# A new order of steps for a fused attention and expert kernel

**Trace summary.** One profiled execution on the slowest core, in us unless ns is written; L12 is line 12 of the kernel. 1 busy time (PEld: TensorE's weight loads), 2 busy tenths in 40 slices (PEclk: granted clock), 3 DMA queues, 4 the chain that ended last, 5 costly groups with the idle time before them and its releaser, 6 DMA issues.

```text
span 270.8 us, 5443 instructions; the slowest of 8 cores (262.4 to 270.8 us)
## 1 busy us (share of the span) xinstructions
PE 249.7 (92%) x1976; PEld 182.5 (67%) x1976; DVE 190.8 (70%) x439; ACT 126.2 (47%) x245; POOL 79.6 (29%) x95
## 2 busy tenths in 40 slices
PE   6399999999899998899998999898999999999995
PEld 2168898888585866664564245543468999999994
DVE  1317827677867895789696967889588789695471
ACT  1035265353453735464585554556573245353430
POOL 8340000300110110011827586955652113250000
PEclk9959999999999999999799999999999999999999
DMA  5980896636794886895906960000000001010101
GB/s 72 286 288 13 179 204 147 138 68 142 165 202 105 179 187 156 222 233 115 243 2 175 213 140 2 0 1 2 1 2 0 0 4 39 1 41 0 41 0 39
DMA packets 16650, 27.40 MB, mean 101 GB/s; under 512 B 3323, under 2 KB 7025, under 8 KB 16625
## 3 DMA queue, kind: packets, MB, share of 16 engines
q1 hardware_dynamic: 16097, 26.95, 41.9%
q10 hardware_dynamic: 528, 0.11, 0.2%
HBM read 7.79 MB, written 1.05 MB: 33 GB/s over the span
## 4 chain that ended last, share of the span: by engine, by line
PE 64%; DVE 13%; SPq 8%; DMA 6%; issue 4%; ACT 3%; ACTq 0%; DVEq 0%
PE gen L1035 19%; PE gen L1295 10%; SPq L531 8%; PE st L1130 6%; PE o L1163 6%; DVE mx L839 6%; DMA late<-winT 4%; PE gen L1097 4%; PE sum L1163 3%; PE st L1035 3%; PE gen L1228 3%; DMA stacked<-pack 2%; PE st L1295 1%; DVE pack L831 1%; ACT probs L733 1%
## 5 line engine op out<-in xcount | busy, mean ns | idle before, releaser
L839 DVE TENSOR_REDUCE mx<-gen 128x1 f32<-128x512 f32 (+3 forms) x110 | 67.4, 673 | 20.8 <-PE gen L1097 20.7
L733 ACT ACTIVATE probs<-st 128x512 f32<-128x512 f32 (+2 forms) x112 | 60.6, 579 | 40.7 <-PE st L1130 34.7
L1130 PE MATMUL st<-stacked 97*128 97x512 f32 (+3 forms) x184 | 46.3, 348 | 5.4 <-ACT probs L733 3.8
L1130 PEld LDWEIGHTS st<-stacked 97*128 97x128 f32 x184 | 27.5, 190 | 23.8 <-issue 10.3
L628 POOL TENSOR_TENSOR xt_lo<-o_n,xt_hi 128x512 fp32r<-128x512 f32 (+2 forms) x12 | 14.3, 1188 | 85.7 <-ACT xt_hi L741 85.7
L1295 PE MATMUL gen<-late 128*128 128x256 f32 x126 | 30.1, 380 | 0.0
L643 POOL TENSOR_TENSOR late<-probs 128x512 f32<-128x512 f32 x18 | 22.8, 1288 | 18.7 <-ACT probs L733 12.0
L1163 PE MATMUL o<-probs,v_sb 128*32 128x512 f32 (+4 forms) x368 | 28.0, 418 | 0.0
L1295 PEld LDWEIGHTS gen<-late 128*128 128x128 f32 x126 | 22.7, 190 | 2.4
L996 DVE SCALAR_TENSOR_TENSOR th<-th,late 128x256 f32<-128x256 f32 x36 | 15.9, 441 | 9.4 <-ACT th L784 9.3
L662 POOL TENSOR_TENSOR cw<-sp,half 128x16 f32<-128x16 f32 x4 | 12.0, 2996 | 23.1 <-DVE sp L987 23.1
(11 more groups left out here) (203 smaller groups left out, 519.2 us busy)
## 6 DMA issues: line engine op xcount, KB each, us to landing
stacked<-pack SPq DMA_DIRECT2D x120, 128.0 KB, 2.5
late<-winT SPq DMA_DIRECT2D x3, 768.0 KB, 11.2
stacked<-pack SPq DMA_DIRECT2D x24, 96.0 KB, 2.3
late<-w SPq DMA_DIRECT2D x6, 384.0 KB, 4.4
late<-x SPq DMA_DIRECT2D x2, 512.0 KB, 4.5
out<-late SPq DMA_DIRECT2D x4, 256.0 KB, 2.1
late<-woutT SPq DMA_DIRECT2D x3, 256.0 KB, 11.1
probs<-x SPq DMA_DIRECT2D x2, 256.0 KB, 6.2
```

Source lines behind the costliest of these rows:

```text
L733: ac.activation(queries(probs[:, (k - 1) % 2, g * BANK:(g + 1) * BANK]), queries(st[:, g % 2 * BANK:(g % 2 + 1) * BANK]), ACT.Exp, scale=S ...
L839: ve.tensor_reduce(mx[:, slot(number(l, u, hg)), t0:t0 + n], bk[:, 0:n * lev.width].rearrange("p (t k) -> p t k", k=lev.width), AX_X, ALU. ...
L1130: last = te.matmul(st[:, c:c + qv], stacked[0:97, slot(h), 0, g, c0 + kt * P:c0 + (kt + 1) * P], stacked[0:97, slot(h), 1, g, c0:c0 + qv], ...
```

**Old kernel.**

| | before |
|---|---|
| time, median of 3 runs | 269.72 us (269.43 to 270.14) |
| profiled execution | 272.58 us, its span 270.8 us (core 2) |
| spans of the 8 cores | 262.4 to 270.8 us |
| TensorE busy | 249.7 us, 92% |
| VectorE busy | 190.8 us, 70% |
| ScalarE busy | 126.2 us, 47% |
| GpSimd busy | 79.6 us, 29% |

**Computes.**

```python
# per level l of 3 (chunk 128, 256, 512; stride chunk - 64), B=8, L=1024, D=256, 8 heads of 32:
def _mha(x, Win, bin_, Wout, bout):
    q, k, v = split(x @ Win.T + bin_, 3)                 # heads split off
    attn = softmax(einsum('bqhd,bkhd->bhqk', q, k) * dh ** -0.5)
    return einsum('bhqk,bkhd->bqhd', attn, v).reshape(B, T, D) @ Wout.T + bout
outs = [_mha(cur[:, i:min(i + chunk, L)], *params[level]) for i in range(0, L, stride)]
cur = concatenate(outs, axis=1)[:, :L]
...
x = x + attn_levels(layernorm(x))
# then 8 experts, 2 chosen per token, and a shared one, hidden 128, on X = layernorm(x):
activation = sqrt(softplus(einsum('btd,ed->bte', X, routing_W) + expert_bias))
combine = top-2 values of activation at their experts, 0 elsewhere
x = x + silu(X @ sW1 + sb1) @ sW2 + sb2 + sum_e combine_e * (silu(X @ rW1_e + rb1_e) @ rW2_e + rb2_e)
```

**Patch.** Only the string `ORDER` is different. It has the same words, in another order; the functions that read it are unchanged.

```diff
--- before.py
+++ after.py
@@ -120,22 +120,22 @@
 
 
 ORDER = """
-E1.2 E1.1 T0 T1 E1.3 A1 C1.2 C1.1 C1.3 K0 Q0 V00.2 D0.0 G0.0 K1 Q1 D0.1 D0.2 D0.3 B1.0 M0 E1.0 G1.0 R0 C1.0 D1.0 B1.1
-V00.0 B1.2 M1 ST ST K2 R1 ST D1.1 D1.2 ST Q2 V01.0 : G2.0 ; I ST A2 D1.3 ST K3 Q3 D2.0 M2 N ST V01.2 ST D2.1 G3.0 D2.2
-: H I ; N H R2 B2.0 B2.1 C2.2 D3.0 D2.3 B2.2 PO K4 D3.1 Q4 V10.0 D3.2 M3 ST ST D3.3 D4.0 R3 G4.0 ST ST C2.3 : ; G4.1
-ST ST K5 ST ST M4 R4 I Q5 C2.0 C2.1 ST D4.1 : N D4.2 G5.0 H ; ST I D4.3 ST V10.2 ST N ST H D5.0 G5.1 ST ST D5.1 D5.2
-PR K6 M5 Q6 ST ; G6.1 R5 : ; D5.3 ST ST G6.0 : ST I ST N K7 ST Q7 D6.0 D6.1 H D6.2 D6.3 V11.2 D7.0 ST D7.1 M6 ST Z0
-G7.1 ST : R6 : ; ; I L0 D7.2 N H G7.0 ST ST V11.0 K8 M7 Q8 ST ST ST G8.3 ; R7 : D8.0 D7.3 ST Z1 G8.0 ST L1 D8.1 D8.2
-ST V20.0 ST ST G8.1 D8.3 ; ST ST : ST G8.2 X0 I ST Y0 ST ST K9 M8 Q9 N D9.0 R8 D9.1 : : H G9.0 ; ; L2 ST ST ST ST I
-G9.1 N ST ST V20.2 ST H ST G9.2 ; ST ST ; G9.3 Y1 P1 ST X1 ST K10 D9.2 D9.3 K11 ST M9 Q10 ST ; D10.0 : R9 G10.3 ST Y2
-ST Q11 ST ST ST G10.0 ST ST D10.1 : I ; ST N ST ST G10.1 H ST ST ; ; D10.2 ST G10.2 ST ST : ; D10.3 M10 ST R10 G11.3
-ST ST V21.2 ; G11.1 ST : I ST ST X2 X3 N V21.0 ST ST G11.0 H ST ; ST D11.0 ST G11.2 ST O0 ST ST D11.1 a0 O2 n0 D11.2
-ST a1 M11 ST ; ST t0 R11 : ST n1 ST D11.3 l0 p0 ; e0 q0.0 ST ST q0.1 t1 ST ; ST q0.2 ST : I ST ST N l1 ST ST : ; : c0
-H ; d0 e1 ST ST q1.0 b0.0 q1.1 w0.0 ST p1 q1.2 b0.1 ST w0.1 ST w0.2 b0.2 ST w0.3 ST : ; : ; I c1 N b0.3 H w0.4 w0.5
-b0.4 w0.6 y0.00 O4 a2 w0.7 d1 O6 y0.10 w0.8 y0.11 n2 b1.0 w1.0 y0.01 a3 w1.1 t2 b1.1 w1.2 y0.02 l2 n3 e2 p2 y0.12 b1.2
-b1.3 q2.0 q2.1 b1.4 w1.3 w1.4 q2.2 w1.5 w1.6 w1.7 w1.8 y1.00 y1.10 t3 c2 y1.01 y1.11 l3 d2 e3 q3.0 y1.02 b2.0 q3.1 p3
-q3.2 b2.1 w2.0 b2.2 w2.1 w2.2 y1.12 w2.3 b2.3 w2.4 w2.5 w2.6 y2.00 w2.7 c3 b2.4 d3 y2.10 y2.11 b3.0 w2.8 w3.0 y2.01
-y2.02 w3.1 y2.12 b3.1 w3.2 b3.2 b3.3 b3.4 w3.3 w3.4 w3.5 w3.6 y3.10 y3.00 w3.7 w3.8 y3.11 y3.01 y3.02 y3.12
+E1.2 E1.1 T0 T1 E1.3 C1.1 A1 PO C1.3 K0 Q0 K1 C1.2 D0.0 B1.0 V00.2 G0.0 D0.1 Q1 D0.2 E1.0 D0.3 D1.0 M0 B1.1 C1.0 G1.0
+D1.1 R0 V00.0 B1.2 K2 ST ST D1.2 Q2 V01.0 M1 ST ST A2 R1 D1.3 ; G2.0 D2.0 : ST D2.1 I ST K3 Q3 ST M2 N V01.2 D2.2 ST
+G3.0 D2.3 : H D3.0 ; I B2.0 N H C2.2 D3.1 B2.1 R2 B2.2 M3 K4 Q4 C2.3 ST D4.0 ST R3 G4.0 ST D3.2 ST C2.1 D3.3 : D4.1 ;
+G4.1 I ST D4.2 ST C2.0 M4 K5 R4 N Q5 ST ST PR H : G5.0 ; ST D4.3 ST D5.0 Z0 V10.0 ST ST I N G5.1 D5.1 ST H D5.2 ST
+V10.2 K6 M5 Q6 D5.3 ST D6.0 L0 R5 ST D6.1 : G6.1 ; ; : Y0 G6.0 ST I ST K7 ST ST N Q7 ST V11.2 ST M6 ST H G7.1 ST R6 :
+: ; D6.2 D7.0 D7.1 ; I N D6.3 ST G7.0 D7.2 H ST Z1 V11.0 K8 M7 Q8 D7.3 ST ST G8.3 ; D8.0 R7 : ST ST G8.0 ST V20.0 ST
+D8.1 ST G8.1 ST ; D8.2 : ST ST D8.3 G8.2 ST ST X0 I K9 ST ST M8 Q9 : D9.0 R8 : N G9.0 ; ST D9.1 ST ST H G9.1 ; X1 ST I
+ST N V20.2 ST ST H G9.2 ST ST Y1 ; ; ST G9.3 ST ST D9.2 X2 K10 D9.3 Q10 ST M9 ST : ; R9 G10.3 D10.0 ST ST L1 K11 ; ST
+ST X3 G10.0 ST Q11 ST : ST L2 I ST D10.1 ST ST N Y2 D10.2 G10.1 ST ST ; ; ST G10.2 ST ST D11.0 : ST G11.3 ST ST V21.2
+M10 R10 ; G11.1 H ; D11.1 : ST I N ST D10.3 V21.0 ST H G11.0 ST ST ST ; ST G11.2 ST ST O0 D11.2 ST M11 a0 n0 ST ST : ;
+ST ST t0 ST O2 l0 R11 e0 p0 D11.3 ST a1 ; ST ; q0.0 ST q0.1 ST ST : q0.2 ST n1 ST c0 I ST N ST t1 P1 ST ST : ; H l1 ST
+d0 p1 ST : ; e1 b0.0 ST b0.1 q1.0 ST w0.0 ST w0.1 q1.1 q1.2 w0.2 ST ; c1 : : ; I b0.2 N w0.3 w0.4 w0.5 y0.00 d1 H b0.3
+w0.6 w0.7 b0.4 O4 a2 w0.8 n2 y0.10 b1.0 y0.01 w1.0 y0.11 t2 w1.1 O6 b1.1 b1.2 l2 a3 e2 y0.02 q2.0 w1.2 w1.3 y0.12 q2.1
+y1.10 q2.2 p2 b1.3 b1.4 n3 y1.00 w1.4 w1.5 c2 w1.6 w1.7 w1.8 t3 y1.01 d2 y1.11 l3 e3 p3 b2.0 w2.0 b2.1 q3.0 y1.02 w2.1
+w2.2 q3.1 q3.2 b2.2 w2.3 y1.12 b2.3 w2.4 w2.5 c3 y2.00 w2.6 y2.10 y2.11 b2.4 d3 w2.7 w2.8 b3.0 y2.01 b3.1 w3.0 b3.2
+w3.1 y2.02 w3.2 w3.3 y2.12 w3.4 b3.3 w3.5 w3.6 w3.7 b3.4 w3.8 y3.10 y3.00 y3.01 y3.11 y3.02 y3.12
 """
```

**Forecast.** TensorE was taken as the bound, busy for 249.7 of 270.8 us. The sum was 269.7 - 1.5 - 0.5 + 0.7 + 0.3 = 268.7 us, within 265.8 to 272.0.

**Effect.** New time over old: 1.0115, so slower.

| | before | after |
|---|---|---|
| time, median of 4 runs | 269.93 us (269.43 to 270.66) | 274.26 us (272.18 to 274.57) |
| ratio after / before | | 1.0115, 95% interval 1.0061 to 1.0168 |
| profiled execution, its span | 272.58 us, 270.8 us (core 2) | 274.26 us, 272.4 us (core 5) |
| spans of the 8 cores | 262.4 to 270.8 us | 266.3 to 272.4 us |

The new order is slower, by 1.2% in the ratio and by 1.6% between the two medians; 268.7 us had been predicted.

What follows compares the result with a forecast made beforehand.

Steps and rivals of the forecast that it cites:

- 1.5 us: Between 150 and 190 us: gain from placing VectorE's SBUF operations away from GpSimd's additions, 1.5 us of some 1 to 2.
- 0.5 us: Gain of 0.5 us from the rest of TensorE's idle stock between 40 and 190 us.
- 0.3 us: Loss of 0.3 us from moving the expert weights' split from about 138 to about 187 us, where VectorE is busiest.
- About 0.7 us later: At the start: output weights' split before the first K projection delays the first packed Q by about 0.7 us.
- the rival way to 272 us: Late expert split holds ScalarE and VectorE before the last attention group, TensorE waiting: 272 us; slower by over 0.3%: 0.31.
- About 13 us: At the start: about 13 us of TensorE's idle time is the wait for first weights, which an order cannot touch.
- the 21 us: Whole kernel: TensorE's idle time, 21 us, which with the stretching of single operations is all that can change.
- the 10.5 us of the middle: From 40 to 190 us: TensorE idle for 10.5 us, taken as the whole stock for a new order.

**Why the prediction of a small gain was wrong.**

The prediction was 268.7 us: 1.5 us from separating VectorE's SBUF operations from GpSimd's additions, 0.5 us from other idle time, less 0.7 us for the early split of the output weights and 0.3 us for the late split of the expert weights. The kernel took 274.26 us, a ratio of 1.0115 (1.0061 to 1.0168).

**The main cause is the early split of the output weights.** ScalarE and VectorE then stand in front of it until its inputs have landed (ScalarE for 3.64 us on the profiled core), and the first attention work stands behind it. Moved to the start alone, in the old order, it made the kernel 1.0116 (1.0014 to 1.0219) times as long, and put back alone, in the new order, it left 1.0042 (0.9999 to 1.0086). Both edits move one word of the list. The median span of cores at full clock (a mean of 0.998 or more) was 264.1 us before, 267.4 us after, and 264.5 us with this word put back.

- "About 0.7 us later" for the first packed Q, the price of this split, is the step that failed: it measured 1.9 us on the way to the first restacking DMA in the new order, and some 2 us of the kernel by the two ratios (0.7% of 270 us). The prediction had seen that its transfers end at about 21 us, but counted only its 1.5 us of VectorE work, and not that ScalarE, which was free at 18 us, would stand in front of it. On cores at full clock the stretch from the first weights to the first restacking DMA grew from 7.5 to 9.4 us, and in the old order with this split early to 10.7 us (one core). Waiting is not needed for a loss: with the split behind the first group's restacking, when all had landed, the kernel still took 1.0098 (1.0057 to 1.0140), as its four VectorE operations and two DMA issues then stood in front of the first group's maxima and the second group's restacking.
- TensorE's clock was in no term of the sum. The gap at the start left TensorE busy for only 2.51 of 4 us on the profiled core, and the granted clock was 0.82 in that window and 0.50 and 0.83 in the next two of 4 us. In the old order with the split early, 97% of the core spans had a mean clock under 0.9875, against 14% in the kernel before. In the new order such clocks are less clearly more frequent (31% of 32 core spans; the kernel before had 14% in one round of runs and 27% in another), and the profiled core's mean clock is no lower than that of the kernel before (0.987 against 0.981). So the larger part of its loss is seen at full clock: 252.8 us against 250.3 us from the first weights to the end. The rest, up to the 4.3 us between the medians, I read as clock and the luck of the slowest of eight cores, which was not taken apart.
- "1.5 us" from fewer waits between VectorE and GpSimd: the mechanism is real, and the new order removes it (a normalisation from 1.364 to 0.41 us, the mask from 0.79 to 0.18 us), but nothing of it reaches the end. From the first normalisation to the end, cores at full clock take 221.6 us before (141.5 and 80.1) and 222.1 us after (139.6 and 82.5). The 1.9 us by which the middle stretch is shorter come back as 2.4 us in the last, mainly because work moved across the marker (on core 3 TensorE is busy for 79.37 us behind it, against 76.92). That VectorE rows lie on one chain does not make their excess the kernel's.
- "0.5 us" from the rest of TensorE's idle time is missing too: those 222.1 us against 221.6 hold no gain.
- "0.3 us" for the late split of the expert weights, and the rival way to 272 us in which it holds both engines: in the old order this move alone cost 1.0121 (1.0046 to 1.0196), with ScalarE held for 2.13 us and TensorE idle behind it. In the new order it cost nothing that I could find: with both splits put back the ratio was 1.0050 (1.0002 to 1.0098), against 1.0042 with the output split alone put back, in another round of runs. The danger was real, but it was not what made this kernel slow, and 0.3 us can't be told from nothing in these runs.
- "About 13 us" of TensorE's idle time as the wait for the first weights is misread, with no effect on the sum. The weights do come at about 13 us, but TensorE is idle for 2.60 and 4.38 us of that and busy in between (core 2 before, rows below), and the 21 us less the 10.5 us of the middle leave less than 13.

```profile
2.60 5.98 PE L1013 MATMUL st<-ident 128*128 128x512 f32 x10 [2.60 <-POOL ident L593]
12.96 5.49 PE L1228 MATMUL gen<-late 128*128 128x512 f32 x8 [4.38 <-DMA late<-winT]
```

- That an order can't touch this wait holds as far as the runs show, but the stretch right behind it can be lengthened, and that was overlooked.

What stays open: of the remaining 0.4 to 0.5% of the new order no single step was isolated. Its best estimate in the traces, 0.5 us between first normalisation and end, is less than that ratio, and neither interval excludes a remainder near zero.

**What to carry to other kernels.**

When a preparation moves in a list that several engines walk in order, ask first when its last input lands and what stands behind it on every engine and DMA queue that takes part; its own busy time was not its price here. A gap on TensorE is paid twice where its clock falls behind it. When two stretches change by nearly opposite amounts, look whether work only changed sides of the marker. An operation that is stretched by a neighbour is worth its excess only if the stage around it gets shorter when it is gone; compare stages between fixed events before counting it.

**What the runs showed of the hardware.**

The block between VectorE and GpSimd goes both ways: before, VectorE's normalisation took 1.37 instead of 0.41 us beside a GpSimd addition. In the kernel after, on core 3, GpSimd's 128x512 subtraction, 1.27 us elsewhere, took 2.02 us when it came 1.7 us after the start of VectorE's 2.56 us subtraction on SBUF; that one kept its bare time.

```profile
188.32 2.56 DVE L908 TENSOR_TENSOR w_lo<-late,w_hi 128x2304 fp32r<-128x2304 f32 x1 [1.32 <-ACT w_hi L753]
...
189.99 2.02 POOL L628 TENSOR_TENSOR xt_lo<-o_n,xt_hi 128x512 fp32r<-128x512 f32 x1 [2.86 <-ACT xt_hi L741]
```

From 188.32 + 2.56 = 190.88 us to the end at 192.01 us are 1.13 us, a little less than the subtraction's own time, as if it had waited for the end of VectorE's. "SBUF — State Buffer" of the Trainium skill, section "Terms", has the two engines arbitrate for one pair of ports, held for the full instruction; the rows agree. VectorE's transposes from SBUF to SBUF were not seen stretched (longest 0.712 us, median 0.711 us over 12, in both kernels, core 3), not even the one of 0.71 us at 147.39 us after, when GpSimd's additions had begun at 147.31 us.
